# Unused matmuls of 32 rows and 32 columns, and four of them behind each early expert product

## The diff under test

Each unused matmul now reads 32 rows of both operands, and 32 columns of the stationary one, and writes 32 partitions; the number of columns streamed (256 or 512) stays. In each round the block of 22 behind the six early products goes away, and four stand behind each of the six, the last included: 24 in all.

```diff
+WARM_ROWS = 32
...
             def pe_keep_warm(dst, n):
 
                 for _ in range(n):
-                    nc.tensor.matmul(dst, picks_sb[:, 0:P].bitcast(BF16), picks_sb[:, 0:dst.shape[-1]].bitcast(BF16),
-                                     start=True, stop=True)
+                    nc.tensor.matmul(dst[0:WARM_ROWS, :], picks_sb[0:WARM_ROWS, 0:WARM_ROWS].bitcast(BF16),
+                                     picks_sb[0:WARM_ROWS, 0:dst.shape[-1]].bitcast(BF16), start=True, stop=True)
...
                 for v, (p, j) in enumerate(l0m_ahead):
                     if v == L0_EARLY:
-                        pe_keep_warm(bank(0, 3), 22)
                         for i in range(J):
                             pe.wait_ge(l0m_route, i + 1)
                             pe_turn_combine(pe, bank(i, 2), i, 16).then_inc(l0m_prod, 1)
                     if v >= J:
                         pe.wait_ge(l0m_pair, v - J + 1)
                     products(p, j).then_inc(l0m_early, 1)
+                    if v < L0_EARLY:
+                        pe_keep_warm(bank(0, 3), 4)
```

## The computation

```python
# _L0_ffn_ref, in outline; x is layernormed, 512 tokens for each of 4 sequences
scores = softmax(x @ gate_w.T)                      # 16 experts in 4 groups
keep the 2 best groups by scores + gate_b, then the 2 best experts in them
y  = sum over the chosen experts e of
     weight[e] * ((silu(x @ We1[e] + be1[e]) * (x @ We3[e] + be3[e])) @ We2[e] + be2[e])
y += (silu(x @ ws1 + bs1) * (x @ ws3 + bs3)) @ ws2 + bs2   # shared experts
x  = x + tanh(g_ffn[0]) * y
```

## Where the time went without the edit

| what | value |
|---|---|
| time, median of 3 (lowest to highest) | 733.47 us (732.98 to 733.77) |
| the profiled execution's own time | 734.21 us |
| its span, slowest core (4) | 732.4 us |
| spans of the 8 cores | 725.2 to 732.4 us |
| mean granted clock of cores 3, 4, 6 / of the others | 0.979 / 0.988 |
| TensorE busy, core 4 | 663.6 us (91%) |
| of it line 321, the unused matmuls | 91.1 us, 394 of them |
| share of line 321 in the chain that ended last | 6% |
| VectorE / ScalarE / GpSimd busy | 419.7 / 246.8 / 161.2 us |

### Its profile

The page is one execution under the profiler, slowest core; times in us unless marked ns, Lnnn a source line. Parts: engine busy times, 40 slices in busy tenths (PEclk is TensorE's granted clock), DMA queues, the critical chain, the costliest instruction groups (busy, mean ns, idle before and its releaser), DMA issues.

```text
span 732.4 us, 8209 instructions; the slowest of 8 cores (725.2 to 732.4 us)
## 1 busy us (share of the span) xinstructions
PE 663.6 (91%) x3042; PEld 327.9 (45%) x3042; DVE 419.7 (57%) x1075; ACT 246.8 (34%) x402; POOL 161.2 (22%) x165
## 2 busy tenths in 40 slices
PE   4879997999889889997998998999999989999877
PEld 3454443335655454442345674433422343433543
DVE  4784573458997883672458983523714464443632
ACT  1243252122551343152123543434656322221412
POOL 2141142004442141241004540000179210000010
PEclk9999999999999989999999999999999999999998
DMA  8996000000002000000000000000000000000000
GB/s 177 233 280 181 1 1 0 0 0 2 1 1 52 1 1 1 0 1 0 0 1 0 2 1 1 0 1 0 1 0 1 0 1 1 1 0 0 1 1 7
DMA packets 18648, 17.47 MB, mean 24 GB/s; under 512 B 8563, under 2 KB 15376, under 8 KB 18480
## 3 DMA queue, kind: packets, MB, share of 16 engines
q1 hardware_dynamic: 18608, 16.95, 9.3%
HBM read 16.82 MB, written 0.13 MB: 23 GB/s over the span
## 4 chain that ended last, share of the span: by engine, by line
PE 69%; DVE 21%; issue 4%; ACT 3%; POOL 2%; DMA 1%; SPq 1%; POOLq 0%; DVEq 0%; ACTq 0%
PE psum L321 6%; PE psum L988 4%; PE psum L1295 4%; PE psum L958 4%; PE psum L340 4%; PE psum L1280 3%; DVE arena L619 3%; PE psum L959 3%; PE psum L1993 3%; PE psum L2001 3%; PE psum L1994 3%; PE psum L1639 3%; DVE arena L620 3%; DVE arena L631 3%; PE psum L527 3%
## 5 line engine op out<-in xcount | busy, mean ns | idle before, releaser
L378 POOL TENSOR_TENSOR rstd<-var,minus_half 128x4 f32<-128x4 f32 (+1 forms) x41 | 37.3, 910 | 291.8 <-DVE var L358 271.7
L321 PE MATMUL psum<-picks_sb 128*128 128x512 bf16 (+1 forms) x394 | 91.1, 381 | 0.0
L656 POOL TENSOR_TENSOR arena<-arena 128x616 f32<-128x616 f32 x44 | 53.4, 1217 | 86.5 <-DVE arena L634 86.5
L321 PEld LDWEIGHTS psum<-picks_sb 128*128 128x128 bf16 x394 | 40.2, 103 | 39.8 <-issue 8.9
L587 ACT ACTIVATE arena<-arena 128x616 f32<-128x616 f32 x48 | 34.2, 716 | 56.4 <-DVE arena L620 56.4
L527 PE MATMUL psum<-consts_sb,arena 128*128 128x128 f32 x240 | 38.4, 294 | 15.9 <-POOL arena L656 15.7
L364 DVE TENSOR_SCALAR XN<-psum,mv,rstd 128x128 f32<-128x128 f32 x138 | 46.7, 401 | 4.6 <-POOL rstd L378 4.4
L347 DVE BATCH_NORM_STATS2 stats<-psum 128x6 f32<-128x128 f32 x138 | 31.2, 284 | 21.8 <-PE psum L328 21.4
L511 PE MATMUL psum<-arena,FA 128*128 128x308 f32 x128 | 42.6, 421 | 0.0
L527 PEld LDWEIGHTS psum<-consts_sb,arena 128*128 128x128 f32 x240 | 27.9, 148 | 31.5 <-POOL arena L656 27.9
L619 DVE TENSOR_REDUCE arena<-psum 128x8 f32<-128x616 f32 x48 | 37.2, 775 | 7.4 <-PE psum L511 6.1
(11 more groups left out here) (379 smaller groups left out, 1142.2 us busy)
## 6 DMA issues: line engine op xcount, KB each, us to landing
l2w_sb<-in_w_dram SPq DMA_DIRECT2D x2, 1408.0 KB
blocks_sb<-in_blocks_dram SPq DMA_DIRECT2D x1, 2048.0 KB
l1w_sb<-in_W_dram SPq DMA_DIRECT2D x1, 2048.0 KB
we_sb<-in_We_dram SPq DMA_DIRECT2D x3, 512.0 KB, 9.8
XT<-in_x_dram SPq DMA_DIRECT2D x4, 256.0 KB, 4.4
l2w_sb<-in_w_dram SPq DMA_DIRECT2D x2, 512.0 KB
blocks_sb<-in_blocks_dram SPq DMA_DIRECT2D x1, 960.0 KB, 9.3
FC<-in_attn_mask_dram SPq DMA_DIRECT2D x4, 154.0 KB, 4.2
```

What stands on the lines that cost most here:

```text
L321: nc.tensor.matmul(dst, picks_sb[:, 0:P].bitcast(BF16), picks_sb[:, 0:dst.shape[-1]].bitcast(BF16), start=True, stop=True)
L378: nc.gpsimd.tensor_tensor(rstd[j][:, 0:n], var[j][:, 0:n], minus_half[:, 0:n], ALU.pow)\
L656: nc.gpsimd.tensor_tensor(w, w, row_inv[u % RING].unsqueeze(2).to_broadcast([P, HU, S2]), ALU.mult)\
```

## On the chip

Slower: a run takes 8.1% more time than it did.

The changed kernel takes 792.4 us (median of 10 runs) against 733.6 us for the kernel before on the same chip. The ratio is 1.081, with a 95% interval of 1.079 to 1.084: 59 us, 8% slower. Every ratio here compares fast executions alone, since in some executions of either kernel one die is granted a lower clock and the time is longer (872.4 us for one of the changed kernel's ten, 802.1 and 818.6 us for two of the kernel before). All cores are slower, with spans of 784.1 to 794.2 us where they were 725.2 to 732.4. Their mean granted clock is 0.881 to 0.896 where it was 0.979 to 0.988.

A forecast was written before the change was run, and what follows sets the result against it. Where the change moves work, VectorE's routing was taken to set the time in both rounds. The sum was 2 x (0 to -0.7) us with 0.45 us hidden, most likely -0.7 us: 732.8 us, range 729.0 to 746.0.

The forecast's parts named there:

- The unused matmuls keep their 91 us and cover the same waits: Unused matmuls, whole kernel: the narrower form streams as many columns, so their length of 91 us and the waits covered stay.
- The rival: Waits filled by unused matmuls: 32 x 32 holds no clock, ten more drops at 1 to 1.7 us, about 747 us; a fifth.
- The spacing cost nothing, as forecast: Early products, both rounds: 24 unused matmuls instead of 22 add 0.45 us, hidden ahead of VectorE's routing; nothing gained or lost there.
- forecast 1.71 + 0.88: Early products: one product takes 1.71 us, and four unused matmuls behind each delay the next by 0.88 us.
- The clock still dropped behind it, as expected: Gap ahead of the routing: most of the clock drop stays; if it went, 1 to 1.7 us a round would be won.
- GpSimd's sixth multiplication missing the routing in part: End of the routing: it starts about 4.4 us later, near 114.2, and may partly miss it; 0 to 0.7 us gained per round.
- one such operation took 1.37 us beside a multiplication: VectorE's routing: the same operation took 0.29 us without a GpSimd multiplication, so each delays the routing by about 1.1 us.

## Looking back

### Why the prediction was wrong

The forecast was no real change (732.8 us, range 729 to 746). The kernel took 792.4 us against 733.6, 8.1% slower.

**The cause.** The unused matmuls stopped doing what they are there for. They fill TensorE's waits, and in the full form its clock is held at, or brought back to, 2.4 GHz behind them; with 32 rows it hardly is. With only the form of the unused matmuls narrowed and their places left alone, the kernel took 794.9 us (ratio 1.087, interval 1.082 to 1.092). With only their rows narrowed to 32 it took 792.8 us (1.084), and with only their columns narrowed to 32 it took 734.8 us (1.004). With 64 rows it lost 4.1%, with 96 rows 0.5%. So it is the number of rows that costs the clock. In the changed kernel 13 unused matmuls ahead of the first experts ran for 5.72 us at a granted clock of 0.50, where the full form had brought the clock back on the way and took 4.17 us. The clock stayed at 1.2 GHz from 88 to past 108 us, although TensorE had no idle time from 92 us on.

**The sizes agree.** The mean granted clock of the slowest core fell from 0.979 to 0.881. As shares of the span that fall short of full speed this is 0.021 x 732.4 = 15 us before and 0.119 x 794.2 = 95 us after. That is 79 us more lost pace. TensorE was busy 71.6 us longer and idle 9.8 us less, which makes the 62 us by which the span grew. With 64 rows the lost pace is 0.078 x 763.9 = 60 us, 44 more than before, and the span is 31.5 us longer (the two ran on different chips, so this is rough).

**"The unused matmuls keep their 91 us and cover the same waits": this step failed.** That was the forecast's term for the narrower form, and it put the form's effect on the clock at nothing. The length did stay the same at full clock (13 took 2.97 us in either form where the clock had not fallen), and the sum stopped there. It took the clock as given, though these instructions exist to keep it up. Their busy time became 120.7 us, and the real matmuls behind them ran at half pace too.

**The rival was the right one, with too small a chance and price.** The prediction named narrow matmuls that hold no clock as its way to a slower kernel, and gave it one chance in five and ten further drops of 3.4 us, each costing 1 to 1.7 us: 747 us. The mechanism happened. But a drop didn't end after 3.4 us, since behind it came narrow matmuls where full ones had brought the clock back. The one ahead of the first experts lasted about 24 us (0.50 over 88 to 108, and most of the rest from 0.88 over 84 to 88 and 0.63 over 108 to 112), where before it took 3.4 (0.64 over 88 to 92, 0.93 over 92 to 96). In the whole span the low clock took about 2 x 95 = 190 us, where it had taken 31 (all that is missing from full speed taken as time at 1.2 GHz). The rival also put it down to how much of the array works, and that was wrong: 32 columns use as little of it as 32 rows do.

**The spacing cost nothing, as forecast, though not for the reason given.** With the spacing alone in the full form the kernel took 730.5 us against 731.0 (ratio 0.9986, interval 0.9964 to 1.0007), where 0.7 us of gain had been put. One product and its four unused matmuls took 2.58 us (forecast 1.71 + 0.88), the wait for the routing shrank only from 2.21 to 1.91 us, and the way from the first product to the end of the routing from 18.07 to 17.64 us. The clock still dropped behind it, as expected. The forecast put 0 to 0.7 us a round on GpSimd's sixth multiplication missing the routing in part. It missed nothing: with the spacing alone it ran beside the routing's last operation, which took 1.23 us instead of 0.23. In both kernels each of the six multiplications slowed one routing operation. Against the time that operations of these kinds take alone, that added up to 5.57 us before and to 5.14 with the spacing (first round). That difference is the 0.43 us; that its size lies in the range put down is luck. The forecast's reading that one such operation took 1.37 us beside a multiplication holds, but the multiplication it showed (109.81) started after that operation had ended (109.51). The one beside it is this:

```profile
108.09 1.27 POOL L1072 TENSOR_TENSOR arena<-arena 128x512 f32<-128x512 f32 x1 [0.45 <-ACT arena L1014]
```

**A page beside it.** In the kernel before, the clock was 0.57 behind four microseconds with 1.78 us of work. In the changed kernel TensorE was busy 4.00 of every 4.00 us between 92 and 108 us, and 0.50 was granted. The Trainium skill, page "TensorE: Matmul & The Clock Gate", section "What's actually happening", says that a hardware monitor sets the clock gate by how busy TensorE has been. The first of these rows agrees, the second doesn't. By these runs busy time as the profile counts it isn't enough, the rows that stream matter, and the measurement decides.

### What to carry to other kernels

A matmul that is there to hold TensorE's clock should stream all 128 rows (96 cost 0.5% here, 64 cost 4.1%, 32 cost 8.4%). Its columns can be few: with 32 of 128 the clock was held and brought back as before, rows 32 to 127 of the stationary block being zeros, and the 0.4% lost lies elsewhere (see below). A cheaper form of such a filler is not to be judged by its length: look at the granted clock of the stretch behind it, and try the form alone, apart from where it stands. And where TensorE shows no idle time and yet everything is slow, read the clock row before the busy row.

### What the runs showed of the hardware that was not expected

- **Rows count, columns hardly.** 13 unused matmuls ahead of the first experts took 5.72 us with 32 rows and 128 columns, the clock at 0.50. With 128 rows and 32 columns they took 2.98 us on a core whose clock had not fallen, and 4.02 us on a core whose clock had fallen and came back to 1.00 under them (full form: 4.17).
- **A switch to the narrow form costs time even at full clock.** One product and four unused matmuls took 2.87 us in the changed kernel (117.98 - 115.11) and 2.58 us with the full form, at a granted clock of 1.00 in both. That is 0.29 us for each of six groups, small beside the loss. The form with 128 rows and 32 columns pays too: at 1.00, from the transposes ahead of the 13 unused matmuls to the transposes behind them took 3.49 us (88.68 to 92.17) against 3.29 (88.59 to 91.88) in the full form. The Trainium skill, page "TensorEngine Tiling (Array Packing)", section "Key Properties", says that a change of tiling mode drains TensorE, which would fit; no run here tells it from another cause.
- **The 0.4% of the 32-column form is not the clock's.** Cores at the same mean clock (0.984) took 731.1 us on average in the kernel with 32 columns (14 spans) and 726.8 us in the kernel before on the same chip (28 spans). The 4.3 us between them fit a cost of some tenths of a us for each group of unused matmuls, as just told; that is argued, not tried apart.
- **A clock of 0.81, on one die.** In the kernel with 32 columns, cores 0 to 3 were granted 0.83 to 0.86 over 104 to 108 us with no idle time, and cores 4 to 7 1.00. On core 3 whole windows of 2 us show 0.81, and a pair of product records came every 1.05 us instead of 0.86. So a mean clock between 0.50 and 1.00 is not always a mix of 1.2 and 2.4 GHz, and the times at low clock worked out above are estimates. The Trainium skill, page "TensorE: Matmul & The Clock Gate", section "Seeing it yourself", describes a peak-current limiter that takes a die to 13/16 once three of its cores run dense matmuls; the level and the die agree. It shows with the full form too (0.81 at 74 to 76 us with the spacing alone), so it doesn't tell the forms apart.

The windows of the 32-column kernel on core 0 and on core 4, in that order, and of core 3 over 2 us:

```profile
104.00:108.00 4.00, 4.00 (x10) 0.86 0.01 2
...
104.00:108.00 4.00, 4.00 (x13) 1.00 0.00 2
```
```profile
106.00:108.00 2.00, 2.00 (x6) 0.81 0.00 0
```
